# One ring for probabilities and their turned copies, weight blocks by output halves, new staging and orders in a four-layer cross-attention kernel

### What is the reference?

```python
for i in range(DEPTH):                                  # DEPTH = 4
    h = _ln(x, ln1_g[i], ln1_b[i])
    q, k, v = jnp.split(h @ w_qkv[i], 3, axis=-1)
    x = _mha(_heads(q), _heads(k), _heads(v)) @ w_sa_o[i] + b_sa_o[i] + x
    h = _ln(x, ln2_g[i], ln2_b[i])
    q = h @ w_q[i]
    k, v = jnp.split(context @ w_kv[i], 2, axis=-1)     # context: 375 x 192
    x = _mha(_heads(q), _heads(k), _heads(v)) @ w_ca_o[i] + b_ca_o[i] + x
    h = _ln(x, ln3_g[i], ln3_b[i])
    x = gelu(h @ w_ff1[i] + b_ff1[i]) @ w_ff2[i] + b_ff2[i] + x
# then, once: tok = ctx @ W_proj + b_proj; routed = softmax(x tok^T / 16) tok;
# gates u, r and candidate from [_ln(x), _ln(routed)]; out = _ln((1 - u) x + u cand)
```

### What was edited?

Probabilities and turned copies share one ring of five: a turned copy overwrites the probabilities that it was made from. A block of an input weight holds both 128-row parts for half of the output columns instead of one part for all of them, and a product waits only for the half that it uses; a slot's refill waits for the users of that half. The first four blocks are staged in the ring's memory, the fifth in the values of the second sequence and the sixth at the end of `kT`. Row loads go to 128 partitions instead of 125. The wait for the column vectors is moved from the engines' start to their first use, and the bias addition waits for the normalised rows. All five job lists are new.

```diff
-K_RING, P_RING, PT_RING = 5, 3, 2
+K_RING, P_RING = 5, 5
...
+def users(kind, l, i):
+
+    if kind in OUTPUT:
+        return [("y", l, OUTPUT[kind], b) for b in range(B)]
+    if kind in ("sa_q", "sa_k"):
+        return [("qk", l, hp) for hp in range(4 * i, 4 * i + 4)]
+    if kind in ("ca_q", "ff_1"):
+        return [("q" if kind == "ca_q" else "f", l, j) for j in range(2 * i, 2 * i + 2)]
+    if kind == "sa_v":
+        return [("sv", l, b, i) for b in range(B)]
+    if kind == "ca_v":
+        return [("v", l, b, n) for b in range(B) for n in range(i, 6, 2)]
+    return [("k", l, hp) for hp in range(2 * HP) if hp % HP // 4 == i]
...
 PE_WORDS = (
-    "turn.0.0:0 turn.0.1:1 v.0.0.4:0 v.0.0.1:1 v.0.0.3:2 v.0.0.2:3 v.0.0.0:0 v.0.0.5:1 qk.0.3:2 qk.0.2:3 qk.0.1:2 "
+    "turn.0.1:0 turn.0.0:1 v.0.1.4:0 v.0.1.5:2 v.0.0.5:3 v.0.0.1:1 v.0.0.2:4 qk.0.0:5 qk.0.1:1 qk.0.2:3 qk.0.4:2 "
...
 ACT_WORDS = (
-    "ctx.0 wh.0.ca_v.0 turn.0.0 turn.0.1 wh.0.ca_v.1 wh.0.sa_q.0 wh.0.sa_k.0 v.0.0.4 wh.0.sa_k.1 wh.0.sa_q.1 v.0.0.2 "
+    "wh.0.ca_v.0 warm.Exp.s ctx.1 turn.0.1 wh.0.ca_v.1 ctx.0 wh.0.sa_q.0 turn.0.0 wh.0.sa_k.0 wh.0.sa_k.1 "
...
 DVE_WORDS = (
-    "stat.0.1 stat.0.0 ctx.0 cen.0.0 norm.0.0 cen.0.1 norm.0.1 wl.0.ca_v.0 turn.0.0 turn.0.1 wl.0.ca_v.1 wl.0.sa_q.0 "
+    "stat.0.0 stat.0.1 cen.0.1 norm.0.1 ctx.1 turn.0.1 cen.0.0 norm.0.0 wl.0.ca_v.1 ctx.0 turn.0.0 wl.0.sa_q.0 "
...
 SP_WORDS = (
-    "x ctx.0 rows.0 w.0.ca_v.0 w.0.ca_v.1 w.0.sa_q.0 w.0.sa_k.0 w.0.sa_k.1 w.0.sa_q.1 w.0.sa_v.0 w.0.sa_v.1 ctx.1 "
+    "x w.0.ca_v.0 rows.0 ctx.1 w.0.ca_v.1 ctx.0 w.0.sa_q.0 w.0.sa_k.0 w.0.sa_k.1 w.0.sa_q.1 w.0.sa_v.0 w.0.sa_v.1 "
...
-    P = sb("probs", [T, P_RING, 8 * T])
-    PT = sb("probsT", [128, PT_RING, 8 * T])
+    P = sb("probs", [128, P_RING, 8 * T])
...
-    stages = [VC[:, 0, n * BLK:(n + 1) * BLK] for n in range(KT)] + [VC[:, 1, 2 * BLK:3 * BLK]]
-    stages += [g[:, :, :].rearrange("p f t -> p (f t)")[:, 0:BLK] for g in (qT, kT)]
+    stages = [P[:, :, :].rearrange("p r n -> p (r n)")[:, n * BLK:(n + 1) * BLK] for n in range(4)]
+    stages += [VC[:, 1, 2 * BLK:3 * BLK], kT[:, :, :].rearrange("p f t -> p (f t)")[:, HP * T2 - BLK:HP * T2]]
...
-                    sp.dma_start(RW[0:KC, e % 2, :, :].rearrange("p k d -> p (k d)"),
-                                 rows_in[e:e + 1, :].broadcast_to([KC, 3 * D])).then_inc(rows_loaded[e % 2], 16)
+                    sp.dma_start(RW[:, e % 2, :, :].rearrange("p k d -> p (k d)"),
+                                 rows_in[e:e + 1, :].broadcast_to([128, 3 * D])).then_inc(rows_loaded[e % 2], 16)
...
-                    pool.wait_ge(ln_centred, DVE_NTH["cen", e, b])
+                    pool.wait_ge(ln_xn, DVE_NTH["norm", e, b])
...
+            def wcols(kind, k, c0, n):
+
+                s, c = SLOT[kind] + c0 // HALF, k * HALF + c0 % HALF
+                return WH[:, s, c:c + n], WL[:, s, c:c + n]
...
-                    for i in range(2):
-                        await_block(pe, l, "sa_q", i)
+                    await_block(pe, l, "sa_q", hp // 4)
                     from_normed(o[:, 0:T2], "sa_q", hp * 128, l * PHASES + SA)
-                    for i in range(2):
-                        await_block(pe, l, "sa_k", i)
+                    await_block(pe, l, "sa_k", hp // 4)
...
-                    for i in range(2):
-                        await_block(pe, l, "ca_v", i)
...
+                    await_block(pe, l, "ca_v", n % 2)
...
-                    copy(PT[0:KC, softmax_of(job) % PT_RING, 0:2 * KT * T].rearrange("p (a n) -> p a n", a=2),
+                    copy(P[0:KC, softmax_of(job) % P_RING, 0:2 * KT * T].rearrange("p (a n) -> p a n", a=2),
                          ps[0:KC, bank:bank + 2, 0:KT * T]).then_inc(freeing(job), 1)
```

More of the change, by code:

```diff
@@ L26 @@
 BLK = 1024
+HALF = 512
 PIECE = 256
@@ L45 @@
 OWN_STAGE = 6
-K_RING, P_RING, PT_RING = 5, 3, 2
+K_RING, P_RING = 5, 5
 SOFTMAXES = 4 + HP * B
-USER = {"sa_k": "qk", "sa_q": "qk", "sa_v": "sv", "ca_k": "k", "ca_q": "q", "ca_v": "v", "ff_1": "f"}
 OUTPUT = {"sa_o": SA, "ca_o": CA, "ff_2": FF}
-PE_WORDS = (
[45 rows of a table removed]
-ACT_WORDS = (
[32 rows of a table removed]
-DVE_WORDS = (
[42 rows of a table removed]
-POOL_WORDS = (
[8 rows of a table removed]
-SP_WORDS = (
[10 rows of a table removed]
+def users(kind, l, i):
[10 more added lines that the diff above has]
+    return [("k", l, hp) for hp in range(2 * HP) if hp % HP // 4 == i]
+PE_WORDS = (
[45 rows of a table added]
+ACT_WORDS = (
[31 rows of a table added]
+DVE_WORDS = (
[43 rows of a table added]
+POOL_WORDS = (
[9 rows of a table added]
+SP_WORDS = (
[10 rows of a table added]
 WIDE = ("ss", "st", "s", "t", "gs", "gn")
@@ L279, in slot_of, with users_before @@
     return SLOT[kind] + i
[L282 to L287, removed]
+def users_before(n):
     for m in range(n - 1, -1, -1):
         if slot_of(m) == slot_of(n):
-            _, lay, kind, _ = WEIGHTS[m]
-            return ("y", lay, OUTPUT[kind], 1) if kind in OUTPUT else LAST_JOB[USER[kind], lay]
-    return None
+            return users(WEIGHTS[m][2], WEIGHTS[m][1], WEIGHTS[m][3])
+    return []
 def softmax_at(n):
@@ L318, in check_order @@
             assert g < 0 or at["s", g // (2 * HP), g % (2 * HP)] < at["k", l, hp]
-    turned, used = {"ss": "st", "s": "t"}, {"ss": "sp", "s": "p"}
[L320 to L324, removed]
-        if m >= PT_RING:
-            k2, l2, i2 = softmax_at(m - PT_RING)
-            assert at[used[k2], l2, i2] < at[turned[kind], l, i]
+    used = {"ss": "sp", "s": "p"}
+    for m in range(P_RING, L * SOFTMAXES):
+        (kind, l, i), (k2, l2, i2) = softmax_at(m), softmax_at(m - P_RING)
+        assert at[used[k2], l2, i2] < at[kind, l, i]
     for kinds in ("ss", "s"), ("sp",), ("p",), ("y",):
@@ L330, in check_order @@
     assert max(at["p", L - 1, p] for p in range(HP)) < min(at[job] for job in of_kinds(PE_ORDER, "tT", "tk"))
-    assert {job[2] for job in WEIGHTS[4:6]} <= {"sa_q", "sa_k"}
 check_order()
@@ L543, in wblock, with by_context_columns, by_context_rows @@
                 return WH[:, s, :], WL[:, s, :]
+            def wcols(kind, k, c0, n):
+                s, c = SLOT[kind] + c0 // HALF, k * HALF + c0 % HALF
+                return WH[:, s, c:c + n], WL[:, s, c:c + n]
             def turn(o, src, n):
                 return nc.tensor.transpose(o, src, ident[0:n, 0:n])
-            def by_context_columns(o, main, rest, c0, n, b):
+            def by_context_columns(o, main, rest, b):
                 (mh, ml), (rh, rl) = main, rest
-                cc = slice(c0, c0 + n)
-                three(o, mh[:, cc], ml[:, cc], CT[:, b, 0, :], CT[:, b, 1, :], True, False)
-                nc.tensor.matmul(o, rh[:, cc], CT[:, b, 2, :], start=False, stop=False)
-                return nc.tensor.matmul(o, rl[:, cc], CT[:, b, 2, :], start=False, stop=True)
-            def by_context_rows(o, main, rest, c0, r0, n, b, t):
+                three(o, mh, ml, CT[:, b, 0, :], CT[:, b, 1, :], True, False)
+                nc.tensor.matmul(o, rh, CT[:, b, 2, :], start=False, stop=False)
+                return nc.tensor.matmul(o, rl, CT[:, b, 2, :], start=False, stop=True)
+            def by_context_rows(o, main, rest, b, t):
                 tt = slice(t * KC, (t + 1) * KC)
                 (mh, ml), (rh, rl) = main, rest
-                cc, cr = slice(c0, c0 + n), slice(r0, r0 + n)
-                three(o, CT[:, b, 0, tt], CT[:, b, 1, tt], mh[:, cc], ml[:, cc], True, False)
-                nc.tensor.matmul(o, CT[:, b, 2, tt], rh[:, cr], start=False, stop=False)
-                return nc.tensor.matmul(o, CT[:, b, 2, tt], rl[:, cr], start=False, stop=True)
+                three(o, CT[:, b, 0, tt], CT[:, b, 1, tt], mh, ml, True, False)
+                nc.tensor.matmul(o, CT[:, b, 2, tt], rh, start=False, stop=False)
+                return nc.tensor.matmul(o, CT[:, b, 2, tt], rl, start=False, stop=True)
             def high_ready(e, b):
@@ L573, in from_normed @@
                 for k in range(2):
-                    wh, wl = wblock(kind, k)
-                    nc.tensor.matmul(o, wh[:, c0:c0 + 128], hTh[:, k, :], start=k == 0, stop=False)
-                    nc.tensor.matmul(o, wl[:, c0:c0 + 128], hTh[:, k, :], start=False, stop=False)
+                    wh, wl = wcols(kind, k, c0, 128)
+                    nc.tensor.matmul(o, wh, hTh[:, k, :], start=k == 0, stop=False)
+                    nc.tensor.matmul(o, wl, hTh[:, k, :], start=False, stop=False)
                 for b in range(B):
@@ L579, in from_normed @@
                 for k in range(2):
-                    wh, _ = wblock(kind, k)
-                    last = nc.tensor.matmul(o, wh[:, c0:c0 + 128], hTl[:, k, :], start=False, stop=k == 1)
+                    wh, _ = wcols(kind, k, c0, 128)
+                    last = nc.tensor.matmul(o, wh, hTl[:, k, :], start=False, stop=k == 1)
                 return last
@@ L618, in _ @@
                     high_ready(l * PHASES + SA, b)
```

(117 more changed lines are left out.)

### What does the profiler show before the change?

The page is one execution under the profiler, slowest core; times in us unless marked ns, Lnnn a source line. Parts: engine busy times, 40 slices in busy tenths (PEclk is TensorE's granted clock), DMA queues, the critical chain, the costliest instruction groups (busy, mean ns, idle before and its releaser), DMA issues.

```text
span 572.7 us, 12566 instructions; the slowest of 8 cores (563.9 to 572.7 us)
## 1 busy us (share of the span) xinstructions
PE 521.4 (91%) x4260; PEld 438.8 (77%) x4260; DVE 408.3 (71%) x779; ACT 349.2 (61%) x894; POOL 138.6 (24%) x189
## 2 busy tenths in 40 slices
PE   0599999999888999999999999999999989999964
PEld 0388888878787878778987877778987877779854
DVE  1768868787676779887667768896647558886655
ACT  1458646795546937875547658884548548983411
POOL 1145410024022323622224013022154020121000
PEclk9999999999998999999999999999999989999987
DMA  7533410034462233240350423321352013310000
GB/s 195 218 108 116 142 66 2 1 112 149 137 166 83 78 104 141 86 136 3 101 174 3 148 102 87 111 64 38 101 171 79 1 65 109 115 38 26 4 1 18
DMA packets 14795, 51.48 MB, mean 90 GB/s; under 512 B 1638, under 2 KB 1862, under 8 KB 14732
## 3 DMA queue, kind: packets, MB, share of 16 engines
q1 hardware_dynamic: 14732, 50.67, 28.3%
HBM read 50.44 MB, written 0.23 MB: 88 GB/s over the span
## 4 chain that ended last, share of the span: by engine, by line
PE 73%; DVE 11%; issue 6%; DMA 5%; ACT 3%; POOL 1%; DVEq 0%; SPq 0%; POOLq 0%; ACTq 0%
PE ps L546 11%; PE ps L722 8%; PE ps L746 8%; PE ps L537 8%; PE ps L539 6%; PE ps L538 6%; PE ps L575 5%; PE ps L581 4%; PE ps L576 4%; DMA stage<-weights 3%; DMA event_rows<-rows 2%; DVE x_normed L1042 2%; PE ps L664 2%; ACT probs L846 2%; PE ps L554 2%
## 5 line engine op out<-in xcount | busy, mean ns | idle before, releaser
L514 POOL TENSOR_TENSOR w_low<-stage,w_high 128x256 fp32r<-128x256 f32 x128 | 98.8, 805 | 245.8 <-ACT w_high L840 245.8
L846 ACT ACTIVATE probs<-ps,minus_max 112x112 f32<-112x112 f32 (+1 forms) x258 | 116.6, 488 | 31.5 <-DVE minus_max L1077 20.4
L840 ACT ACTIVATE w_high<-stage 128x1024 fp32r<-128x1024 f32 x78 | 82.4, 1068 | 24.0 <-DMA stage<-weights 16.9
L1077 DVE TENSOR_REDUCE minus_max<-ps 112x2 f32<-112x750 f32 x64 | 58.0, 934 | 20.2 <-PE ps L722 19.8
L575 PE MATMUL ps<-hT_high,w_high 128*128 128x224 f32 x256 | 66.3, 283 | 3.8 <-ACT hT_high L840 2.6
L546 PE MATMUL ps<-ident,probs 112*125 112x112 f32 (+1 forms) x518 | 68.6, 275 | 1.1 <-DVE probs L1088 0.7
L546 PEld LDWEIGHTS ps<-ident,probs 112*125 112x125 f32 (+1 forms) x518 | 60.0, 174 | 10.5 <-issue 4.9
L576 PE MATMUL ps<-hT_high,w_low 128*128 128x224 f32 x256 | 65.6, 280 | 0.0
L504 POOL TENSOR_TENSOR rstd<-var_eps,minus_half 112x1 f32<-112x1 f32 x30 | 21.9, 731 | 172.2 <-DVE var_eps L984 172.2
L1014 DVE TENSOR_TENSOR w_low<-stage,w_high 128x1024 fp32r<-128x1024 f32 x46 | 56.4, 1231 | 9.7 <-ACT w_high L840 9.6
L846 ACT ACTIVATION_READ_ACCUMULATOR probs<-ps,minus_max 112x1 f32 x258 | 58.9, 229 | 0.0
(11 more groups left out here) (136 smaller groups left out, 1083.6 us busy)
## 6 DMA issues: line engine op xcount, KB each, us to landing
stage<-weights SPq DMA_DIRECT2D x78, 512.0 KB, 4.1
event_rows<-rows SPq DMA_DIRECT2D x14, 375.0 KB
values<-weights SPq DMA_DIRECT2D x4, 512.0 KB, 15.9
values<-ctx_t SPq DMA_DIRECT2D x2, 376.0 KB, 9.5
qT<-weights SPq DMA_DIRECT2D x1, 512.0 KB, 15.6
kT<-weights SPq DMA_DIRECT2D x1, 512.0 KB, 14.6
X<-x SPq DMA_DIRECT2D x1, 224.0 KB, 3.0
out<-values SPq DMA_DIRECT2D x2, 112.0 KB, 1.9
```

The source lines that it names most:

```text
L514: last = nc.gpsimd.tensor_tensor(WL[:, slot_of(n), cc], stages[stage_of(n)][:, cc], WH[:, slot_of(n), cc].bitcast(F32), ALU.subtract)
L840: return nc.scalar.activation(o, i, ACT.Copy)
L846: last = nc.scalar.activation(p, s, ACT.Exp, bias=least, scale=scale, accum_out=total)
```

### How long did it take before?

| | |
|---|---|
| time, median of 3 runs | 573.91 us (573.58 to 574.17) |
| the profiled execution: its time, its span | 574.21 us, 572.7 us |
| spans of the 8 cores | 563.9 to 572.7 us |
| TensorE busy | 521.4 us (91%) |
| VectorE busy | 408.3 us (71%) |
| ScalarE busy | 349.2 us (61%) |
| GpSimd busy | 138.6 us (24%) |
| weight loads to staging, 512 KB each | 78 in the two standing buffers, median 4.1 us to landing |

### What did the forecast say?

TensorE was taken to set the time, with only its idle time to be had: 573.9 less 9 us at the start and 2 us of the stall at 150 us gave 562.9, predicted as 563 us, range 557 to 570.

### Did it help?

The edit saved 2.8% of the run time.

The changed kernel takes 557.83 us (median, 556.98 to 558.55); the kernel before took 574.04 us beside it. The ratio is 0.9716, 95% interval 0.9699 to 0.9734: 16.2 us faster. The profiled execution has spans of 549.0 to 556.6 us on the 8 cores, against 563.9 to 572.7 us.

What follows compares the result with a forecast made beforehand.

Steps and rivals of the forecast that it cites:

- the work on TensorE does not change: TensorE in the body: almost never idle, its work unchanged, so only idle time at start, bad stretch and tail can be had.
- the merged ring: Softmaxes in flight: one ring holds five, as three plus two did; it only loosens when they move, credited nothing.
- The start: First 24 us, TensorE idle 21.2: earlier row load and weight halves bring the first long products forward; 9 us off.
- the first long products at 13 us instead of 22.4: Start, with splitting: a product needs one weight half and not two, so the first long products come at 13 us.
- the first four loads: Start: x, one weight half, row load and one context, 1.5 MB at 183 GB/s, about 8 us after issue at about 2.
- The stall at 150 us: 150 to 200 us, TensorE idle 6.65 us: finer waits by halves refill slots earlier, new orders move blocking copies; 2 us credited.
- the two weight loads: Body: weight loads of 7.59 and 7.58 us on the chain, said to stand before the stall at 150 us.
- The tail: End of the kernel: it keeps its serial chain; 0 us credited.
- The slower side: ScalarE weight copy before an eviction at each layer: three more 6.65 us stalls, start gives only 5; about 589 us; slower 0.08.

### Why was the prediction right or wrong?

The time came out inside the forecast range, at its low end, and faster as forecast; but by luck: the largest term of the sum, 9 us at the start, gave 0.9, and 10.5 us came from a term that was put at nothing.

- **The main cause was missed.** Of the 16.0 us that the mean span lost, 10.5 come from TensorE changing less often between kinds of job. The forecast said that the work on TensorE does not change, and it gave the merged ring nothing and the new orders, with the finer waits, only 2 us of one stall. That step failed. The same 4260 matmul rows took 509.9 us busy on the slowest core instead of 521.4, and on the mean of 8 cores the non-idle time between the first long product and the closing update fell by 13.0 of the 16.0 us that the span lost. The new lists run jobs of one kind (transposes, scores, value products, split-float products) together: TensorE changes kind 241 times instead of 306, and from value products to transposes once instead of 29 times. A change to or from scores or value products costs 93 to 202 ns by the traces, and the time of TensorE's rows beyond their steady pace, away from idle gaps and at full clock, fell from 34.9 to 24.4 us, so 10.5 us. That the price is real was measured by itself: 112 extra pairs of value products ahead of the jobs that make keys and values made the kernel take 602.24 us, 112 extra transposes in the same places 565.23 us, 37.0 us apart with own times that differ by 9.3 us. And the changed kernel with only TensorE's list traded about, back to 306 changes, spent 8.7 us more of such time, while a list traded about at 241 changes spent 0.6 us more. The other 2.5 of the 13.0 us are rows just before idle gaps (1.1), the first 7 us and stretches at a halved granted clock (0.8), and one job that moved behind the end of the stretch (0.6).
- **The start: 9 us forecast, 0.9 us measured** (mean first long product 21.20 to 20.31 us). The step that failed was "the first long products at 13 us instead of 22.4". The row load did come earlier, and normalising began at 11.38 us instead of 15.54. But the new lists take context 1 first, while the waits still count contexts from 0: VectorE, at context 1, waits for a count of two, which is both contexts, and stands 4.05 us with the other sequence's rows behind it. With the waits set by the place in the list and nothing else changed, the first long product came at 16.47 us in the mean and the kernel took 551.93 us, 5.9 us less than the change as made. The forecast read which data come first, and not what each wait counts. The 13 us were not reached even so, and two more steps were too short. On the slowest core of that run (first long product at 17.90 us) context 1 landed at 12.95 us, where the forecast had the first four loads in at about 10. Then come the copies of context 1, its splitting and the normalisation of the other sequence, whose transposes stand ahead of the first long product in TensorE's list; they start at 17.57 us.
- **The stall at 150 us: 2 of 6.65 us forecast, 4.8 gone there** (1.87 us idle is left). It was several gaps, and the second of the two weight loads that the forecast put before it ended inside it, at 172.92 us, 1.91 us idle behind it. New stalls stand elsewhere, as the forecast allowed: between 300 and 400 us idle time went from 2.88 to 5.11 us. Between the first long product and the closing update TensorE's idle time fell by 4.3 us in the mean of the cores. Which part of the change took the stall away was not tested.
- **The tail: 0 forecast, 2.1 us lost** from the closing update to the end: 0.6 us are the job that moved into it, and TensorE's idle time there grew by 1.2 us (12.75 to 13.98). Why it waits more was not tested.
- **The slower side** did not happen, and its weight copies on ScalarE were not tried alone. That in-order engines can block one another for far more than the stall before was seen in other runs: three lists for TensorE alone, with jobs one or two places off in most cases, made of the kernels before and after, took 585.87, 605.58 and 640.63 us, with 13 to 45 us more idle time than the kernels that they were made from.

What the shared ring is worth alone was not run. The lists show that it is used: at the layer's end five transposing jobs stand ahead of the first of their value products, and the ring of two turned copies allowed two. The weight blocks by halves and the new staging were not run alone either.

### What carries over to other kernels?

On a busy TensorE count how often the list changes between full-array products, 64-row scores and 64-column products, and run jobs of one kind together as far as rings and waits allow; read the price from start to start in the timeline, since the profile books such time as busy (here 521.4 and 509.9 us for the same rows). When an order of loads is turned round, look at every counting wait on them: a count means the place in the list, not the item. Change the lists of in-order engines together: changed on TensorE alone, three lists here cost 28 to 67 us.

### What did the runs show of the hardware that was not expected?

A change of kind on TensorE costs little between transposes and split-float products (3 and 15 ns), 93 ns into value products or scores from either, 96 to 99 ns between scores and value products, and 185 to 202 ns from cross scores or their value products back to transposes or split-float products. Besides, the first product of a run takes 406 ns instead of 315 (cross scores) or 147 instead of 96 (value products). One extra transpose of 112 columns between split-float products costs about 0.11 us in all (0.03 us to the next product and 0.08 us at that one), a pair of value products, four rows, about 0.45 us (0.34 us up to the next product, 0.11 us at that one) and 0.09 us more going in.
